# Moving VectorE's copy of the swapped rope rows ahead of the row maxima of the smallest softmax entry

**Profiler page.** How to read it: one execution, slowest core, us unless ns; L and a number is a source line. 1 busy time by engine, 2 the same in 40 slices (tenths; PEclk the granted TensorE clock), 3 DMA queues, 4 the chain that set the end, 5 groups by cost and what they waited for, 6 DMA issues and landing times.

```text
span 1471.2 us, 35638 instructions
## 1 busy us (share of the span) xinstructions
PE 1241.6 (84%) x12848; PEld 760.2 (52%) x12848; DVE 1083.6 (74%) x1826; ACT 986.5 (67%) x1901; POOL 778.5 (53%) x408
## 2 busy tenths in 40 slices
PE   6797887888888887999986788888888888799996
PEld 4344554555555554444553455555555555544553
DVE  6548888888888888245577788888888888724555
ACT  6438888888998998011125889988998999701111
POOL 2108999996777774011112777767676767301111
PEclk9759999999999999999998999999999999899999
DMA  8459988888887889500100798888888788850000
GB/s 280 147 174 192 162 185 160 184 174 162 158 163 153 163 155 154 184 1 15 71 22 15 137 157 163 162 157 159 160 156 163 153 163 155 151 177 1 15 14 29
DMA packets 631411, 196.62 MB, mean 134 GB/s; under 512 B 612800, under 2 KB 618048, under 8 KB 630464
## 3 DMA queue, kind: packets, MB, share of 16 engines
q1 hardware_dynamic: 631360, 195.94, 64.0%
HBM read 37.36 MB, written 7.50 MB: 30 GB/s over the span
## 4 chain that ended last, share of the span: by engine, by line
issue 35%; POOL 22%; DVE 16%; ACT 12%; PE 10%; SPq 3%; DMA 1%; DVEq 0%; POOLq 0%; ACTq 0%
DVE nmax L948 7%; ACT ps L714 6%; POOL work L506 5%; POOL work L504 5%; POOL work L508 4%; ACT work L721 4%; POOL work L510 3%; DVE big L988 2%; DVE work L1004 2%; PE ps L1222 2%; PE ps L1218 1%; PE ps L1256 1%; SPq L383 1%; SPq L380 1%; DVE work L968 1%
## 5 line engine op out<-in xcount | busy, mean ns | idle before, releaser
L1004 DVE SCALAR_TENSOR_TENSOR work<-ps,work 128x1024 f16<-128x1024 f32 (+1 forms) x320 | 356.2, 1113 | 100.7 <-ACT work L721 98.4
L714 ACT ACTIVATE ps<-ps,nmax 128x512 f32<-128x512 f32 (+7 forms) x512 | 365.1, 714 | 70.5 <-DVE nmax L948 67.9
L948 DVE TENSOR_REDUCE nmax<-ps 128x1 f32<-128x512 f32 (+7 forms) x512 | 367.0, 748 | 40.7 <-PE ps L1260 40.2
L1256 PE MATMUL ps<-akT,work 128*128 128x512 f16 (+3 forms) x768 | 253.3, 330 | 89.3 <-POOL work L510 56.9
L721 ACT ACTIVATE work<-ps 128x1024 f16<-128x1024 f32 (+1 forms) x320 | 300.4, 939 | 37.5 <-ACT ps L714 3.0
L1300 PE MATMUL ps<-lat,work 128*128 128x64 f16 x2304 | 237.6, 194 | 62.8 <-DVE big L988 50.3
L503 POOL TENSOR_TENSOR work<-work,sin_d 64x1024 f32<-64x1024 f32 x62 | 145.9, 2353 | 261.9 <-DVE work L968 173.5
L1300 PEld LDWEIGHTS ps<-lat,work 128*128 128x128 f16 x2304 | 209.4, 98 | 95.6 <-issue 78.5
L1259 PE MATMUL ps<-akT,work 128*128 128x512 f16 (+3 forms) x768 | 252.0, 328 | 0.0
L1260 PE MATMUL ps<-akT,work 128*128 128x512 f16 (+3 forms) x768 | 251.7, 328 | 0.0
L1302 PE MATMUL ps<-lat,work 128*128 128x64 f16 x2304 | 237.9, 194 | 0.0
(11 more groups left out here) (157 smaller groups left out, 2101.8 us busy)
## 6 DMA issues: line engine op xcount, KB each, us to landing
work<-work SPq DMA_TRANSPOSE x640, 3.2
big<-in_x SPq DMA_DIRECT2D x4, 1024.0 KB, 6.6
big<-in_wot SPq DMA_DIRECT2D x8, 512.0 KB, 4.4
work<-in_wot SPq DMA_DIRECT2D x8, 512.0 KB, 5.1
work<-in_x SPq DMA_DIRECT2D x8, 512.0 KB, 5.2
work<-split_weights SPq DMA_DIRECT2D x2, 2048.0 KB, 14.2
out<-work SPq DMA_DIRECT2D x8, 512.0 KB, 2.8
work<-split_weights SPq DMA_DIRECT2D x2, 1184.0 KB, 8.2
```

The lines of the kernel that those rows point to most:

```text
L714: ins = act.activation(scores_of(e)[:, lo:hi], scores_of(e)[:, lo:hi], ACT.Exp, bias=nmax[:, k:k + 1], accum_out=rsum[:, a, i:i + 1])
L948: ins = dve.tensor_reduce(nmax[:, k:k + 1], scores_of(e)[:, lo:hi], AX_X, ALU.max, negate=True)
L1004: dve.scalar_tensor_tensor(out=parts[j][:, cols:2 * cols], in0=scores_of(e)[:, 0:cols], scalar=PSCALE, in1=parts[j][:, 0:cols], op0=ALU.mu ...
L1256: pe.matmul(out, qh[a][:, at], akT_h[:, 2, keys], start=True, stop=False)
```

**Timings so far.**

| what | value |
|---|---|
| time, median of 3 runs | 1472.46 us (1459.9 to 1474.29) |
| the profiled execution | 1473.07 us, span 1471.2 us |
| busy: PE, DVE, ACT, POOL | 84%, 74%, 67%, 53% of the span |
| chain that ended last, by engine | issue 35%; POOL 22%; DVE 16%; ACT 12%; PE 10% |
| the exchange on VectorE (L968) | x62, median 0.686 us each |
| POOL L503 waited for DVE L968 | 173.5 us in 52 times |
| PE L1256 waited for POOL L510 | 56.9 us in 38 times |

**Computes.**

```python
q = _rms_norm(x @ wq_a.T, q_norm_w) @ wq_b.T            # 32 heads, 128 plain + 64 rope columns
q_nope, q_pe = (q[..., :QK_NOPE], q[..., QK_NOPE:])
q_pe = _apply_rope(q_pe, cos[None, :, None, :], sin[None, :, None, :])
...
scores = (jnp.einsum('bshd,bthd->bhst', q_nope, k_nope) + jnp.einsum('bshd,btd->bhst', q_pe, k_pe)) * scale
causal = jnp.tril(jnp.ones((s, s), bool))
scores = jnp.where(causal[None, None], scores, jnp.finfo(scores.dtype).min)
probs = jax.nn.softmax(scores, axis=-1)
out = jnp.einsum('bhst,bthd->bshd', probs, v).reshape(b, s, NH * V_DIM)
```

**Change tried.** VectorE's exchange for the second head (at entry 0, in all pairs but the first) and for the next pair's first head (at entry 6, in all pairs but the last) is issued before the row maxima of the small entry and no longer after them. The exchange of the first pair at entry 1 stays behind the maxima. No instruction is added or removed, and the other engines' programs are the same.

```diff
         def pair(b, p, first, last):
             for e in range(NE):
-                largest(b, p, e)
                 if e == 0 and not first:
-                    exchange(head_no(b, p, 1), 1)
-                if e == 1 and first:
                     exchange(head_no(b, p, 1), 1)
                 if e - 1 == Q_SLOT[0] and not last:
                     exchange(head_no(b, p + 1, 0), 0)
+                largest(b, p, e)
+                if e == 1 and first:
+                    exchange(head_no(b, p, 1), 1)
                 if e:
                     low_part(b, p, e - 1)
```

**Effect.** New time over old: 1.0069, so slower.

The changed kernel takes 1481.53 us (median of 20 runs, 1463.28 to 1485.1), the kernel before 1472.39 us (20 runs, 1457.95 to 1477.65). The ratio is 1.0069 with a 95% interval of 1.0042 to 1.0096: slower by 6 to 14 us. The profiled execution took 1484.69 us. Executions of both kernels fall into two groups some 13 to 16 us apart, and within each group the changed kernel's median is the higher one, by 5.8 and by 8.4 us.

A forecast was written before the change was run, and what follows sets the result against it. ScalarE and VectorE together were taken to bound the loop in steady pairs of 29.7 us. Losses of 0.45 and 0.1 us, 0.55 us a pair over some 25 pairs, gave 13 us: 1485 us, between 1468 and 1494.

The forecast's parts named there:

- an earlier rotation brings nothing: Steady pairs: GpSimd starts about 0.6 us sooner, but the next scores wait for VectorE's low part anyway; no gain.
- At entry 0: First head's small entry: ScalarE's 0.52 us wait before the next exponential takes up nearly all the delay; 0.1 us net.
- At entry 6: Second head's small entry: ScalarE loses 0.6 us, some 0.15 us come back in the next wait for maxima; 0.45 us net.
- The pairs in which GpSimd also splits weights: First five or so pairs: GpSimd, busy splitting weights, sets the pace; they should not change.
- The sum: Whole kernel: some 25 pairs times 0.55 us give 13 us slower, 1485 us.

**Why the prediction was right, and which of its terms were off.**

**The main cause.** The changed kernel is slower by a factor of 1.0069 (1.0042 to 1.0096) because VectorE's copy of 0.69 us runs ahead of the row maxima for which ScalarE is waiting, once per pair at a place where ScalarE can't make up the whole delay. That place is entry 6, the short first entry (512 score columns) of a pair's second head; entry 0 is that of the first head. At entry 6 the exponential of the short entry, called the small one here, starts 0.71 us later, counted from ScalarE's own copy. The waits of the next two exponentials give back 0.42 us, and 0.29 us stay; a steady pair grows from 29.71 to 29.99 us. With the copy moved at entry 6 alone the pair was 29.99 us too; moved at entry 0 alone it was 29.71 us. With the copy in front but cut from 0.69 to 0.19 us it was 29.71 us.

**The forecast that an earlier rotation brings nothing** held in the steady pairs. GpSimd's rotation stood for 22% of the chain of work that ended last, and for 4% after the change, which made the kernel slower. Started 0.5 us sooner without any maxima pushed back, it left the pair at 29.71 us. The next scores were waiting for VectorE's low part anyway: they start 0.06 us behind its end in the kernel before and 0.05 us behind it in the changed one.

**At entry 0** the prediction let ScalarE's wait of 0.52 us before the next exponential take up nearly all of the delay, with 0.1 us left per pair. That held and was a little too high: the next exponential starts 0.09 us later, the third behind the small one 0.01 us, and with only this copy moved the pair did not grow.

**At entry 6** the step was right and its size off: 0.45 us a pair were forecast and 0.28 us measured. The prediction took a delay of 0.6 us, which was 0.71 us, and gave back 0.15 us of it in the next wait for maxima, where 0.42 us came back. The next exponential gained 0.15 us, and the one behind it another 0.27 us, because a wait that disappears gives back more than its row shows. The row of that wait has 0.17 us, but in these traces the instructions of ScalarE that follow without a wait start some 0.10 us before the one ahead of them ends (with the change, the exponential at 494.34 behind a high part that runs from 493.42 to 494.44).

**The pairs in which GpSimd also splits weights** were forecast not to change. That step failed: four of them grew from 30.74 to 31.12 us. There the copy now falls beside a subtraction of GpSimd and takes 0.99 to 1.54 us, and GpSimd then waits 0.70 us for it. From the start of GpSimd's instruction ahead of that subtraction to the start of its rotation it is 3.08 us where it was 2.89 us, twice a pair, which makes up the 0.38 us. With the copy cut to 64 columns these pairs took 30.28 us in the changed order and 30.27 us in the order of before, so it is the copy's length there that costs, and an earlier rotation pays in these pairs.

**The sum** was 25 pairs at 0.55 us (13.75 us, put down as 13), and 1485 us. In the profiled executions the two loops grew by 6.2 us from their first rotation to their last: 20 steady pairs at about 0.285 us are 5.7 us, the four pairs beside the weight splitting 1.5 us, and the first pairs of the loops were 1.0 us shorter in all. The medians differ by 9.1 us. So the mechanism was worth about half of the 13 us, and that the total came close is in part luck: a term that was too large, pairs that were too many, a term that was missing and a difference outside the loops partly offset one another.

The profiled executions differ by another 5.0 us between the last rotation of the first loop and the first of the second, 254.6 us after and 249.6 us before. Part of it is a stretch of 8 us in which the granted clock was 0.57 after and 1.00 before. It does not follow the order of the copy: with the short copy in the order of before the clock was 0.58 in 8 us there and the loops lay 253.2 us apart, and with the copy moved at entry 6 alone they lay 250.7 us apart. Its cause stays open.

**What to carry to other kernels.**

An engine that takes a large share of the chain of waits need not bound the loop: look at what else ends within a tenth of a microsecond of it, here VectorE's low part, before paying for its earlier start. When an instruction is moved ahead of another, follow the delayed one through the next waits of its consumer: the cost is what those waits don't absorb, which was nothing at one place of this loop and 0.28 us at another. A copy also has to be priced for what runs beside it at its new place.

**What the runs showed that was not expected.**

VectorE's copy and GpSimd's instructions hold one another up. While GpSimd splits weights, the timeline after shows two copies (L968) that begin during a subtraction of GpSimd (L483; rows between are left out):

```profile
260.77 1.16 POOL L483 TENSOR_TENSOR big<-big  x1 [0.19 <-POOL big L481]
261.48 1.00 DVE L968 COPY work<-work 32x1024 f32<-32x1024 f32 x1
262.63 2.35 POOL L503 TENSOR_TENSOR work<-work,sin_d 64x1024 f32<-64x1024 f32 x1 [0.70 <-DVE work L968]
...
276.32 1.15 POOL L483 TENSOR_TENSOR big<-big  x1 [0.18 <-POOL big L481]
276.50 1.53 DVE L968 COPY work<-work 32x1024 f32<-32x1024 f32 x1
278.18 2.35 POOL L503 TENSOR_TENSOR work<-work,sin_d 64x1024 f32<-64x1024 f32 x1 [0.70 <-DVE work L968]
```

The copies end 0.55 and 0.56 us after the subtraction does, however early they began, as if they had stood still until then. A copy of 64 columns, which takes 0.19 us alone, did the same in the run with the short copy in the order of before: it took 1.17 us and ended 0.05 us after the subtraction.

```profile
256.34 1.16 POOL L483 TENSOR_TENSOR big<-big  x1 [0.19 <-POOL big L481]
256.38 1.17 DVE L968 COPY work<-work 32x64 f32<-32x64 f32 x1
```

In the kernel before it was the other way round; the subtraction began in a copy that ended at 260.47 and took 1.43 us:

```profile
259.78 0.69 DVE L968 COPY work<-work 32x1024 f32<-32x1024 f32 x1
260.05 1.43 POOL L483 TENSOR_TENSOR big<-big  x1 [0.19 <-POOL big L481]
```

The Trainium skill, "SBUF — State Buffer", section "Who interferes with whom", says that VectorE copies in a two-port mode and GpSimd share one pair of ports, which whoever issues first holds for the whole instruction while the other is blocked. The trace agrees, with 1.53 us for a copy that takes 0.69 us alone.

TensorE's clock was the other surprise: in the changed kernel with other work of ScalarE put into its wait at entry 6, the granted clock fell to a mean of 0.66 over 5 us in the query products, part of it at 1.2 GHz, just after TensorE had stood idle for 1.98 us, in most pairs from then on. ScalarE then waited for the queries, and pairs took 30.6 us where they had taken 29.82 us. The kernel before idles 1.89 us at the same place and kept its full clock, so what set the fall off stays open.
